# First norm's scale and shift applied to the transposed rows, the inner bias added in evictions, loads and first units in another order

## The edit

The scale and the shift of the first norm are applied by VectorE to the transposed normalized rows (`hm`, eight operations for each block of four tiles), in place of the scaled weights, the bias columns and the bias row; K is stored negated on eviction, and V is used unscaled. The inner bias b is kept negated and spread over 128 partitions (`negb`): VectorE adds it as it evicts each V - W@K sum (both halves of both tiles, which ScalarE, or both engines, evicted before), and GpSimd subtracts ga times it from the row of x that an output is added to (`xa`, `less_bias`); the bias matmuls go, but for those of an even core's first stage, which have one row. Both `wmod` sums come first, then theta_K in quarters, then theta_V; an odd core takes W0 ahead of theta_Q, an even core theta_Q ahead of W0. The first block of K is made in one step over eight banks (`k0`). On even cores the rows are loaded singly: ga is summed on VectorE, cb and sb by ScalarE (scaling) and GpSimd (adding), spread over stage 0 and the beginning of stage 1, and gb by GpSimd in stage 6.

```diff
+    out += [("mc", dt) for dt in range(4, DT)] + [("ms", dt) for dt in range(3)] + [("colc",)]
+    out += [("ms", dt) for dt in range(3, DT)] + [("cols",), ("hm", 0), ("k0",)]
...
+    out += [("gr", 0), ("kt", 0, 0), ("n", 0, 0), ("gr", 1), ("n", 0, 1), ("kt", 0, 1), ("n", 0, 2)]
...
+    out += [("w0", dt) for dt in range(DT)] + [("kw", 0, et) for et in range(DT)]
+    if own(0):
+
+        out += [("kw1", 0, 0), ("g", 0, 0), ("kw1", 0, 1), ("row", 0), ("row", 1), ("sc", 0), ("row", 2), ("qw", 0, 0)]
+        out += [("g", 0, 1), ("row", 3), ("qw", 0, 1)] + update(0, 0) + [("row", 4)] + update(0, 1) + [("row", 5), ("xe",)]
+        out += update(0, 2) + [("row", 6), ("b", 0)] + update(0, 3) + [("row", 7), ("bc", 2, 0), ("bc", 2, 1), ("o", 0, 0)]
+        out += update(0, 4) + [("row", 8), ("o", 0, 1)] + update(0, 5) + [("row", 9), ("row", 10)]
...
+            if own(0) and s == 6:
+                fill[i] += [("r5", 2 * i), ("r5", 2 * i + 1)]
+        if own(0) and s == 7:
+            fill[1] += [("bc", 5, 0), ("bc", 5, 1)]
+            fill[2] += [("gb",)]
...
+                    elif kind == "k0":
+
+                        for i in range(2):
+                            free_bank(t, step, i)
+                        for dt in range(DT):
+                            t.wait_ge(S["v_hm"], dt + 1)
+                            if dt % 2 == 0:
+                                t.wait_ge(ld_thK[dt // 2], 16)
+                            for et in K0_ENDS:
+                                m = t.matmul(first_block_bank(et)[:, 0:512], thK[:, dt * D + et * P:dt * D + (et + 1) * P],
+                                             hft[0][:, dt * 512:(dt + 1) * 512], start=(dt == 0), stop=(dt == DT - 1))
+                                if dt == DT - 1:
+                                    m.then_inc(S["p_k"], 1)
...
-                        if et == DT - 1 and s:
-                            after(t, "a_b", "b", s - 1)
-                        elif et == DT - 1:
-                            t.wait_ge(a_init, 1)
                         for jh in range(2):
-                            if et == DT - 1:
-                                t.matmul(R[jh][:, 0:512], half_rows(jh), bb[:, :], start=False, stop=False)
                             m = t.matmul(R[jh][:, 0:512], kblk(Kft[j % 2], et, c0),
                                          Wbf[:, et * D + jh * 512:et * D + (jh + 1) * 512],
                                          start=False, stop=(et == DT - 1))
...
-                        for jh in range(2 * i):
-                            t.matmul(R[2 + jh][:, 0:512], half_rows(jh), bb[:, :], start=False, stop=False)
...
-                            t.matmul(b[:, 0:512], ap(s_ident, jh, [[P, P], [0, P]]), bb[:, :], start=False, stop=False)
+                            if s == 0:
+                                t.wait_ge(g_set, 2)
+                                t.matmul(b[:, 0:512], ap(cdb, 3, [[4, 1], [0, P]]), negb[0:1, jh * 512:(jh + 1) * 512],
+                                         start=False, stop=False)
...
-                                m = t.matmul(b[0:2, 0:512], col_half[:, 1 - jh:3 - jh],
-                                             Gsb[:, cc * D + jh * 512:cc * D + (jh + 1) * 512],
-                                             start=(jh == cc == 0), stop=(jh == cc == 1))
-                        m.then_inc(S["p_b"], 1)
+                                m = t.matmul(b[:, 0:512], ones_q[:, :], Gsb[:, cc * D + jh * 512:cc * D + (jh + 1) * 512],
+                                             start=(cc == 0), stop=(cc == 1))
...
+                    elif kind == "row" and arg[0] >= DT:
+                        n = arg[0]
+                        dt, acc = n % DT, (cb_bc, sb_bc)[n // DT - 1]
+                        s_.wait_ge(ld_row[n % 4], 16 * (n // 4 + 1))
+                        if dt == 0:
+                            s_.wait_ge(S["p_col"], 2)
+                        s_.activation(acc[:, :] if dt == 0 else row_stage(n), row_stage(n), AF.Identity,
...
-                            s_.copy(RHSs[:, o:o + 512], R[2 * cc + jh][:, 0:512]).then_inc(S[f"e_rhs{jh}"], 1)
...
+                    elif kind == "row" and arg[0] < DT:
+                        dt = arg[0]
+                        v.wait_ge(ld_row[dt % 4], 16 * (dt // 4 + 1))
+                        if dt == 0:
+                            v.tensor_scalar_mul(ga_bc[:, :], row_stage(dt), silc[:, 0:1]).then_inc(v_mod, 1)
+                        else:
+                            v.wait_ge(v_mod, 2 * DT + dt)
+                            v.scalar_tensor_tensor(ga_bc[:, :], row_stage(dt), silc[:, dt:dt + 1], ga_bc[:, :],
+                                                   op0=ALU.mult, op1=ALU.add).then_inc(v_mod, 1)
...
+                    elif kind == "hm":
+
+                        j = arg[0]
+                        lo, n = block_cols(j, "k")
+                        if j == 0:
+                            v.wait_ge(S["v_col"], 2)
...
+                            h = hft[j % 2][:, dt * 512 + lo:dt * 512 + lo + n]
+                            v.tensor_scalar(h, h, cac[:, dt:dt + 1], cac[:, DT + dt:DT + dt + 1],
+                                            op0=ALU.mult, op1=ALU.add).then_inc(S["v_hm"], 1)
...
-                            m = v.tensor_scalar_mul(thV[:, dt * D:(dt + 1) * D], thV[:, dt * D:(dt + 1) * D],
-                                                    cac[:, DT + dt:DT + dt + 1])
...
+                        if cc == 0 and s:
+                            after(v, "v_b", "b", s - 1)
+                        elif cc == 0:
+                            v.wait_ge(g_set, 2)
+                        for jh in range(2):
+                            v.wait_ge(S["p_rhs"], AT["p_rhs", step] - 1 + jh)
+                            o = cc * D + jh * 512
+                            v.tensor_add(RHSs[:, o:o + 512], R[2 * cc + jh][:, 0:512],
...
+                        for jh in range(2):
+                            v.wait_ge(S["p_b"], AT["p_b", step] - 1 + jh)
+                            half = negb[:, jh * 512:(jh + 1) * 512]
+                            v.tensor_add(half, half, A[BANK[step, jh]][:, 0:512]).then_inc(S["v_b"], 1)
...
-                        v.wait_ge(ld_xe[g % 2], 16 * ((g - NPRE) // 2 + 1))
+                        if s:
+                            after(v, "g_xa", "xa", g)
+                        else:
...
+                g.wait_ge(v_mod, DT + 2)
+                for i in range(4):
+                    tiles(thK, d_thK, i, 2, ld_thK)
+                g.wait_ge(ld_thK[1], 16)
                 for i in range(2):
-                    g.dma_start(WT[:, 4 * i * D:4 * (i + 1) * D],
-                                ap(d_w0T, 4 * i * P * D, [[D, P], [P * D, 4], [1, D]])).then_inc(ld_w0, 16)
-                g.wait_ge(ld_thV, 16)
-                g.wait_ge(ld_w0, 32)
-                w_cast(g, thQ, d_thQ, ld_Qrw)
-                g.dma_start(rw_bf[:, :], ap(d_rw, 0, [[NE, P], [P * NE, DT], [1, NE]])).then_inc(ld_Qrw, 16)
+                    tiles(thV, d_thV, i, 4, ld_thV)
+                g.wait_ge(ld_thK[3], 16)
+                if NPRE:
+                    first_state()
+                    g.wait_ge(ld_w0[1], 16)
...
+                def less_bias(c):
+
+                    s, cc = c // 2, c % 2
+                    if cc == 0:
+                        after(g, "v_b", "b", s - 1)
+                        if not NPRE and s == 1:
+                            g.wait_ge(bounded, 1)
+                    g.wait_ge(ld_xe[c % 2], 16 * ((c - NPRE) // 2 + 1))
+                    for q in range(4):
+                        x = x2b[:, cc * D + q * 256:cc * D + (q + 1) * 256]
+                        own_.then(g.tensor_mul(gab[:, :], ga_bc[:, q * 256:(q + 1) * 256], negb[:, q * 256:(q + 1) * 256]))
+                        own_.wait()
+                        m = g.tensor_sub(x, x, gab[:, :])
+                        if q < 3:
+                            own_.then(m)
+                            own_.wait()
+                        else:
+                            m.then_inc(S["g_xa"], 1)
+                    after(g, "g_xa", "xa", c)
...
+                    if step[0] == "row" and step[1] >= DT:
+                        n = step[1]
+                        acc = (cb_bc, sb_bc)[n // DT - 1]
+                        g.wait_ge(a_row, n - DT + 1)
+                        if n > DT:
+                            g.wait_ge(g_row, n - DT)
+                        if n % DT:
+                            g.tensor_add(acc[:, :], acc[:, :], row_stage(n)).then_inc(g_row, 1)
+                        else:
+                            g.sem_inc(g_row, 1)
...
+                def load_row(n):
+
+                    if n >= 14:
+                        sy.wait_ge(g_row, n - (9 if n >= 20 else 10))
+                    elif n >= 12:
+                        sy.wait_ge(v_mod, 3 * DT)
+                        sy.wait_ge(g_row, n - 11)
```

(63 more changed lines are left out.)

444 lines of the change are left out of this document (200 added, 244 removed).

## The program it belongs to

```python
h = layernorm(x) * (1 + ca) + sa
# TTT layer, token by token: K, V, Q = h @ theta_K.T, h @ theta_V.T, h @ theta_Q.T
#   g = 2/D * (W @ k + b - v);  W -= LR * outer(g, k);  b -= LR * g;  out = W @ q + b
x = x + bound(ga) * ttt(h)           # bound: |ga| at least 0.25, its sign kept
h = layernorm(x) * (1 + cb) + sb
x = x + bound(gb) * moe(h)           # top 2 of 8 experts and a shared expert
```

## Where the time went without the edit

| | us |
|---|---|
| median of 3 runs | 1510.76 (1509.67 to 1518.6) |
| profiled execution, its own time | 1513.58 |
| its span, slowest core (core 6) | 1511.8 |
| even cores 0, 2, 4, 6 | 1502.6, 1510.5, 1503.5, 1511.8 |
| odd cores 1, 3, 5, 7 | 1501.9, 1489.2, 1495.7, 1490.3 |
| TensorE busy on core 6 | 1362.9 (90%) |
| VectorE, ScalarE, GpSimd busy on core 6 | 694.2, 389.0, 108.7 |
| chain of waits, core 6 | TensorE 75%, DMA 13%, VectorE 7% |

### One profiled run, no edit

How to read it: one execution, slowest core, us unless ns; L and a number is a source line. 1 busy time by engine, 2 the same in 40 slices (tenths; PEclk the granted TensorE clock), 3 DMA queues, 4 the chain that set the end, 5 groups by cost and what they waited for, 6 DMA issues and landing times.

```text
span 1511.8 us, 22596 instructions; the slowest of 8 cores (1489.2 to 1511.8 us)
## 1 busy us (share of the span) xinstructions
PE 1362.9 (90%) x8207; PEld 746.5 (49%) x8207; DVE 694.2 (46%) x1166; ACT 389.0 (26%) x627; POOL 108.7 (7%) x124
## 2 busy tenths in 40 slices
PE   1667659999999999979999999999999999998997
PEld 0333224554554555534445666666666665443453
DVE  4446682854855745743444422222222122236685
ACT  2131133543544444532111221121122120110010
POOL 0000000101101101102000000000000000021220
PEclk9988879999999999989999999999999999999999
DMA  9995538612322212683943769988999994475662
GB/s 229 222 257 187 183 95 226 181 57 77 105 70 78 90 44 78 182 202 109 284 144 98 204 124 181 229 191 148 212 206 163 192 192 116 97 290 213 222 202 108
DMA packets 86356, 245.21 MB, mean 162 GB/s; under 512 B 7766, under 2 KB 7894, under 8 KB 83928
## 3 DMA queue, kind: packets, MB, share of 16 engines
q0 software_dynamic: 44624, 102.26, 35.1%
q1 hardware_dynamic: 33858, 117.98, 22.6%
q10 hardware_dynamic: 7750, 23.35, 5.3%
HBM read 249.88 MB, written 73.40 MB: 214 GB/s over the span
## 4 chain that ended last, share of the span: by engine, by line
PE 75%; DMA 13%; DVE 7%; issue 3%; ACT 1%; POOL 0%; DVEq 0%; ACTq 0%; SPq 0%; POOLq 0%
PE u L974 11%; PE gate L948 9%; PE up L948 9%; PE prep L713 8%; PE gate L940 6%; PE up L940 6%; PE prep L974 6%; PE u L872 3%; DMA ygb<-yx,sl 2%; DMA w0u<-suw 2%; DMA rw_bf<-rw 2%; DMA WT<-w0T 2%; PE up L804 2%; PE gate L837 2%; PE up L837 2%
## 5 line engine op out<-in xcount | busy, mean ns | idle before, releaser
L1480 DVE TENSOR_TENSOR act<-up,sgb 128x640 bf16<-128x640 f32 x64 | 52.8, 825 | 223.5 <-PE up L948 223.5
L1131 ACT ACTIVATE sgb<-gate 128x512 bf16<-128x512 f32 (+1 forms) x80 | 44.2, 554 | 302.9 <-PE gate L940 294.7
L1477 DVE TENSOR_TENSOR act<-up,sgb 128x512 bf16<-128x512 f32 (+1 forms) x80 | 50.8, 637 | 146.1 <-PE up L940 140.5
L1133 ACT ACTIVATE sgb<-gate 128x640 bf16<-128x640 f32 x64 | 45.0, 703 | 250.1 <-PE gate L948 250.1
L974 PE MATMUL u<-w1d,act 128*128 128x512 bf16 x408 | 96.2, 387 | 2.0 <-DVE tmpy L1488 2.0
L974 PE MATMUL u<-w0d,act 128*128 128x512 bf16 x408 | 93.8, 379 | 0.0
L872 PE MATMUL u<-Gsb,Ktk 128*128 128x512 bf16 x256 | 70.7, 392 | 23.5 <-DVE WT L1352 23.5
L1352 DVE TENSOR_TENSOR WT<-WT,u 128x512 f32<-128x512 f32 x128 | 81.6, 679 | 7.3 <-PE u L872 7.2
L713 PE MATMUL prep<-hft,s_thQ 128*128 128x512 bf16 (+1 forms) x320 | 69.0, 365 | 6.7 <-DVE s_thQ L1269 3.8
L948 PE MATMUL gate<-hfe,pair 128*128 128x320 bf16 x512 | 74.8, 299 | 0.0
L948 PE MATMUL gate<-hfe,w0g 128*128 128x320 bf16 x512 | 74.8, 299 | 0.0
(11 more groups left out here) (257 smaller groups left out, 2201.9 us busy)
## 6 DMA issues: line engine op xcount, KB each, us to landing
yx<-ring SPq DMA_DIRECT2D x40, 512.0 KB, 8.3
rowstg<-wmod SPq DMA_DIRECT2D x16, 1024.0 KB, 5.8
hx<-zero ACTq DMA_DIRECT2D x4, 2560.0 KB, 23.6
hxb<-hx ACTq DMA_DIRECT2D x8, 1280.0 KB, 21.2
x2b<-x SPq DMA_DIRECT2D x18, 512.0 KB, 4.3
x2s<-x2b SPq DMA_DIRECT2D x18, 512.0 KB, 5.8
ring<-x2s SPq DMA_DIRECT2D x18, 512.0 KB, 7.9
x2s<-ring SPq DMA_DIRECT2D x18, 512.0 KB, 7.3
```

What stands on the lines that cost most here:

```text
L1131: s_.activation(sgb[n % 2][:, 0:COLS[k]], R[n % 2][:, 0:COLS[k]], AF.Silu).then_inc(a_g2, 1)
L1133: s_.activation(ap(sgb[n % 2], 0, [[ACW, P], [HC, 2], [1, HC]]), ap(gate2, 0, [[1024, P], [512, 2], [1, HC]]), AF.Silu).then_inc(a_g2, 1)
L1477: v.tensor_mul(act[k % 2][:, fj * ACW:fj * ACW + COLS[k]], R[2 + n % 2][:, 0:COLS[k]], sgb[n % 2][:, 0:COLS[k]]).then_inc(v_act, 1)
L1480: v.tensor_mul(ap(act[k % 2], fj * ACW, [[DT * ACW, P], [HC, 2], [1, HC]]), ap(up2, 0, [[1024, P], [512, 2], [1, HC]]), ap(sgb[n % 2], 0, ...
```

## On the chip

The edit cost 5.1% of the run time.

| | before | after |
|---|---|---|
| median, us | 1510.22 (1501.99 to 1518.6, 4 runs) | 1586.26 (1582.35 to 1594.67, 4 runs) |
| ratio, 95% interval | | 1.0511 (1.0437 to 1.0585): slower |
| profiled execution, its own time | 1513.58 | 1582.35 |
| even cores 0, 2, 4, 6, span | 1502.6, 1510.5, 1503.5, 1511.8 | 1578.4, 1576.4, 1580.8, 1578.9 |
| odd cores 1, 3, 5, 7, span | 1501.9, 1489.2, 1495.7, 1490.3 | 1521.5, 1521.9, 1513.0, 1516.8 |

A forecast was written before the change was run, and what follows sets the result against it. Even cores (1511.8 us) and odd cores (1501.9) both bound the time. Even ones would fall to 1455 to 1475; odd ones would save 20 us, lose 6 to waits, net 14 to 16, and end at 1487 us, range 1467 to 1503.

The forecast's parts named there:

- 35 to 45 of the 50 us idle from 80 to 240 us go, and an even core ends near 1455 to 1475: Even cores: less VectorE work and an earlier stage 0 remove 35 to 45 us of TensorE idle time; end 1455 to 1475.
- the three stretches that the prediction added up: Even cores, 80 to 240 us: three 40 us stretches with TensorE busy 22.4, 19.05 and 28.49 us, idle for 50 us.
- puts gb off to stage 6: Even cores: gb leaves VectorE for stage 6, part of what frees 35 to 45 us; no cost of its own was counted.
- odd cores: 20 us of matmuls removed, 6 us of waits added, net 14 to 16 faster: Odd cores' stages: 92 matmuls fewer save 20 us, TensorE waits behind VectorE cost 6; net gain 14 to 16 us.
- the odd cores set the end: End of the kernel: the slowest odd core, at about 1487 us, finishes last; even cores end near 1455 to 1475.
- The way to the other side that was named: Odd stages: evictions queue behind W updates on VectorE, 16 waits of 2.5 us, 40 against 20 saved, 1528 us; slower, chance 0.04.
- 1 us a block: Odd cores: TensorE waits perhaps 1 us in each of 8 blocks where K stands right behind VectorE's eight operations.

## Review

### Why the prediction was wrong

It forecast 1487 us (1467 to 1503), with the odd cores setting the end. The kernel takes 1586 us, set by the even cores. (Two cores share a sequence; a stage is two tiles of the recurrence, and the first matmul of the experts marks the end of an even core's nine stages.)

**The main cause.** The change moved work from a busy VectorE to idle engines and later moments, and in four stages of the even cores that work, or what it delays, now stands in an in-order queue ahead of something TensorE waits for. The even cores' stages 0, 1, 2 and 7 grew by 12.5, 29.9, 22.8 and 26.5 us. For stages 0, 2 and 7, 62 of the 92 us, single edits to the changed kernel show the cause; for stage 1 they show only a part. With 14 of the 16 sums of gb, the sums of cb and sb and the subtraction of ga times b left out, the row loads put behind the loads of x, and the zero fills moved up, the slowest core fell to 1523 us in one run (1519 for the kernel before beside it), and the even cores regained 63 of the 74 us that they had lost by their first expert matmul.

- **Step "35 to 45 of the 50 us idle from 80 to 240 us go, and an even core ends near 1455 to 1475".** This is the step that failed. Stage 0 did start 33 us earlier, and from 80 to 120 us TensorE is busy for 39.19 of 40 us instead of 22.40. But in the whole 160 us its idle time went only from 54.6 to 51.2 us on core 6: the three stretches that the prediction added up gave 15 us, and the one it left out, 120 to 160, took 12 back. The prediction took this idle time for something that goes when VectorE's work goes. Of VectorE's 32.36 us between 160 and 200 only 17.9 were row sums, and when its work there fell to 5.70 us, TensorE's busy time fell as well, from 19.05 to 13.20. The norms of the next block, 14.5 us apart, waited for loads of x; those stood in SyncE's queue behind a load of a modulation row, which waited for an earlier row's sum. With the row loads put behind, stage 0 shrank from 102.8 to 88.2 us; with cb and sb not summed at all, to 80.6.
- **Step "puts gb off to stage 6", counted as free.** It cost 23 us. The 16 partial sums, 3 us each with what lies between them, ended at 659 us on GpSimd, ahead of the subtraction for stage 7's output; VectorE waited 22.1 us for that, and TensorE 21.8 for VectorE. With 14 of the sums left out stage 7 took 55.3 us instead of 78.5. Their engine was idle before, at 108.7 us of work in a whole execution, but its queue holds the path.
- **What the prediction left out: the fills.** The schedule moved the 10 MB of zeros from stage 0 to stage 1's updates. GpSimd's first scatter waits for them; it ran 24 us ahead of stage 2 before and 12 us into it after, and stage 2 grew from 52.9 to 75.7 us. Moved back ahead of stage 1 they gave 20 us in stage 2 and took 23 in stage 0, where the loads of x beside them took 10.5 to 13.8 us instead of 4.5 to 4.9: the place mattered, and the earlier one was not free either.
- **Stage 1, 30 us, which the prediction did not price.** All of it lies ahead of VectorE's first addition to W, which came 57.6 us after the stage's start on core 4 instead of 26.2; the rest of the stage took 44.8 us, and 44.6 before. All of the second norm for the first two tiles, the load into their buffers, the subtraction and the output now come before that addition; before, that norm was in stage 0. Leaving the subtraction out brought 8.5 us to the addition and 4.8 to the stage. Leaving out the sums of cb and sb brought nothing by itself (107.2 us instead of 103.3), and 7 us beside the other edits. No run shortened the stage below 98 us. That the order itself costs the rest is what the trace suggests; it was not shown.
- **Step "odd cores: 20 us of matmuls removed, 6 us of waits added, net 14 to 16 faster".** Both terms came out wrong in the stages. On core 1 TensorE's busy time there fell by 8.2 us, from 696.2 to 688.1, and not by 20, at a mean clock of 0.98 instead of 0.99. (Over the whole execution it fell by 19.3 us, from 1395.7 to 1376.4, but 9 of these lie ahead of the stages and 2 behind them.) Its idle time in the stages grew by 36 us, from 36.2 to 72.2, where 6 had been put down: it waited 19.9 us for scaled rows, more than three times that, and 15.5 us for the bias sums, which the prediction had at nothing and which hold two accumulation banks until VectorE has added them. With the scaling left out for all blocks but the first, the odd cores' first expert matmul came 27 us earlier. It then stood 5 us ahead of before, at 829.9 against 835.0, half of that by an earlier start. The odd cores' spans grew by 24 us in the mean, so they would have missed the forecast by themselves.
- **Step "the odd cores set the end".** Wrong, by 59 us: 1580.8 against 1521.9.
- **The way to the other side that was named, VectorE serving evictions behind the updates of W in every odd stage, 2.5 us each, 1528 us.** The side was right, the mechanism only in its smaller part; that the odd cores ended at 1513 to 1522 us, near its 1528, is luck. On even cores the stages that have the new evictions but neither sums nor fills stayed equal (stages 3 and 5: 63.6 and 63.3 before, 63.6 and 63.6 after). On odd cores the cost was mainly the scaling ahead of K, not the evictions: TensorE waited 4.1 us for those on core 1.

### What to carry to other kernels

Before counting work that goes to an idle engine as free, write down what stands behind it in that engine's queue, and in the queues of its loads: 48 us of small sums on an idle GpSimd cost 23 us of TensorE, and a load that waited for a buffer held the unrelated load behind it. Idle time of the bottleneck in a stretch is not a stock that goes with the busiest engine's work there, and a sum over chosen stretches leaves out where it goes (15 us won in three, 12 lost in the fourth). Follow the chain one or two steps past the engine that the wait names: VectorE was named in each of the four stages, and in three of them it was itself waiting. A count of removed matmuls, even when exact, need not come back as time (8 of 20 us did on core 1, beside more waits and a lower clock), and an operation put directly ahead of the first consumer needs its own duration under load, not 1 us a block.

### What of the hardware was unexpected

The time of the row scaling (VectorE applies scale and shift to the transposed rows, 128x512 at a time) depends on what GpSimd does beside it. One operation took 395 ns at least, 404 in the median and 2567 at most (core 1, the view of one tile; the two times are the starts of the first and the last):

```profile
L1245 DVE TENSOR_SCALAR hft<-hft,cac x64: 395/404/2567, 60.1 to 710.7; 128x512 bf16<-128x512 bf16 x64
```

A block of eight took 2.67 us with GpSimd idle, and on core 1 of the kernel after (timelines of VectorE, then of GpSimd):

```profile
300.65 8.71 DVE L1245 TENSOR_SCALAR hft<-hft,cac 128x512 bf16<-128x512 bf16 x8
```

```profile
303.87 2.85 POOL L1623 TENSOR_SCALAR x2b<-x2b,silc 128x1024 f32<-128x1024 f32 x1
```

8.71 us, while GpSimd was multiplying and adding rows. On the four odd cores 174 of these operations ran with no GpSimd instruction beside them, and took 395 to 412 ns; 27 beside GpSimd's issuing of row loads took no more than 409; each one that took over 450 ns lay beside a multiply or an add. The Trainium skill, "SBUF — State Buffer", section "SBUF: two separate sides", says that VectorE in its faster modes and GpSimd share a pair of ports that one instruction holds as a whole while the other is blocked. The trace agrees that they hold each other up: the longest scaling, 2567 ns from 306.79, lies beside a GpSimd addition of 2.33 us from 306.88. It does not agree that one instruction holds the ports as a whole: inside the multiplication of 2.85 us shown above, one scaling ran in 0.40 us at 305.07, between two of 1.5 us. The two were not run against each other by themselves.

The granted clock fell with the idle time. It was 1.00 from 80 to 120 us, the upper of its two levels (2.4 GHz), where TensorE was busy for 39.19 of 40 us, and 0.62 from 160 to 200, so mostly at the lower (1.2 GHz), where it was busy for 13.20. The mean of core 6 went from 0.966 to 0.948. So waits can cost more than their own length: in stage 1 of core 4, at 0.88 instead of 1.00, TensorE's busy time grew by 12.4 us for 23 instructions more.
